# A graph layer on one Trainium2 core: the transposed attention tile in pairs of columns, stored in 256-byte pieces

## The chip, the cores and the metric

The kernel runs on one core of one Trainium2 chip. The metric is the device time of one execution in microseconds (us); the table below gives the median of three runs. Profiles come from one further execution under the hardware profiler. TensorE (PE) multiplies matrices, VectorE (DVE), ScalarE (ACT) and GpSimd (POOL) do the rest, and SyncE (SP) issues every transfer. All transfers go into one hardware queue, q1, which is served by 16 DMA engines.

## The reference

A layer norm with ReLU gives `h` (4096 x 256). Then two steps of a graph layer run over two adjacency matrices: the given one, and one made from `h` by attention, of which each row keeps only its largest probabilities, up to a mass of 0.9.

```python
def _top_p_attention(X, W1, W2, W3):
    logits = (X @ W1.T @ W2.T) @ (X @ W3.T).T
    probs = jax.nn.softmax(logits, axis=-1)
    idx = jnp.argsort(-probs, axis=-1)
    sp = jnp.take_along_axis(probs, idx, axis=-1)
    keep_sorted = jnp.cumsum(sp, axis=-1) - sp < 0.9
    mask = zeros(probs.shape, bool).at[rows, idx].set(keep_sorted)
    A = probs * mask
    return A / A.sum(-1, keepdims=True)

h = relu(layernorm(x))
R = (adj + I) / row sums
Z, Xf, Xa = 0, h, h
for n in range(2):
    A = _top_p_attention(Xa, W1, W2, W3)
    Xf = R @ Xf
    Xa = A @ Xa
    Z = Z + Xf @ U1[n].T + Xa @ U2[n].T
out = x + layernorm(h + Z) * ln_g + ln_b
```

## The kernel before

The 4096 rows are cut into 32 tiles of 128. For each of the two steps (`n`) the program runs bodies `b` from -3 to 33; in a body every engine works on several tiles at once, each at another stage. `G = n * 32 + b` numbers the tiles of both steps, and 64 of them pass. There is no scheduler: the order of each engine is the order in which its `body` is written, and engines meet only in semaphores.

One tile's way, by engine:

- TensorE multiplies the logits (L571, L572) in four pieces of 1024 columns into `psL`. VectorE takes them into `E` (L1099, three buffers), ScalarE exponentiates in place (L757).
- ScalarE and GpSimd search a threshold over three rounds of sums (L713, L720, L451 to L482). VectorE lists what lies below it into `M` (L891, two halves), finds the largest of these in segments (L898) and ranks them (L908 and after), which gives the smallest value that is kept, `ekeep`. `keep` (L975, two halves) sets everything below it in `E` to zero.
- Some rows need more work. Each sets a flag in `flag_a`; a transpose brings the 128 flags onto a few partitions (L1195), `gather_blocks` and `gather_all` (L948, L952) reduce them to one number, and `gathered` (L956) loads it into a register for the branch. Before the change the first `keep` stands ahead of the gather and the second behind the load.
- In the next body VectorE transposes the tile in blocks of 32 x 32 from `E` to `M` (`turn`, L1092), a half of 2048 columns at a time. `M` is both the list's buffer and the transpose's, so the list of the next tile waits until the half is stored (`m_stored`, L1153, L1184).
- The blocks lie 32 partitions by 32; to get the full transpose, partition group `b` and column group `a` must trade places. SyncE does that through memory: `store_turned` (L349) writes a half of `M` to `t_s`, one transfer of 128 rows of 8 KB; `load_turned` (L359) reads it back into `AT`, four transfers of 32 partitions, each row made of four pieces of 2 KB. The load waits for `m_stored` and for the attention that read `AT` before.
- TensorE multiplies `AT` with `XA` (`attention`, L611), again a half at a time: 16 column groups, each a weight load and a product, which the trace shows as 32 of each. In `AT` the 128 weights of a column group lie 16 elements apart.

Between these TensorE multiplies the given adjacency (`adjacency`, L588, L592), eight pieces of 4 matrices a body, four ahead of the first attention half and four behind the second. In step 0 it also projects the finished tile for step 1 (L631 to L650) and ScalarE copies out (L786); in step 1 VectorE adds up the result (L1115) and GpSimd normalises it.

SyncE's order in a body decides much: first `pieces(...)`, adjacency pieces into a ring of 6, each of which waits until TensorE has used the piece six before it (`adj_used`); then store 0, store 1, load 0, load 1 of the transposed tile; then further pieces and the small transfers.

Of the kernel before, what the change touches and what calls it, by code (L numbers as in the profile page):

```python
# [8 lines left out]
AX = mybir.AxisListType.X  # L9
# [5 lines left out]
P = 128  # L15
# [29 lines left out]
def adj_preln_kernel(nc, x_d, adj_d, w1_d, w2t_d, w3t_d, u1t_d, u2t_d, g_d, b_d, out_d):  # L45
# [20 lines left out]
    with ExitStack() as ctx:  # L66
# [12 lines left out]
        z_s = scratch("z_s", (NT, P, D))  # L79
        t_s = scratch("t_s", (2, 2, 4, P // 4, 4, 512))  # L80

# [110 lines left out]
        step_ready = [sem(f"step_ready{i}") for i in range(2)]  # L192
        thr_ready = sem("thr_ready")
        turned = sem("turned")
        al_ready = sem("al_ready")
# [99 lines left out]
        def _(sp):  # L295
# [47 lines left out]
            def store_turned(G, h):  # L343

                sp.wait_ge(turned, 2 * G + h + 1)
                if G >= 2:

                    sp.wait_ge(at_in[h][G % 2], 64 * (G // 2))
                sp.dma_start(t_s[G % 2, h].rearrange("b c a x -> (b c) (a x)"),  # L349
                             M[:, h * HALF:(h + 1) * HALF]).then_inc(m_stored[h], 16)  # L350

            def load_turned(G, h):

                sp.wait_ge(m_stored[h], 16 * (G + 1))
                if G > 0:

                    sp.wait_ge(attn_read, 2 * (G - 1) + h + 1)
                for a in range(4):
                    sp.dma_start(AT[32 * a:32 * a + 32, h * HALF:(h + 1) * HALF].rearrange("c (b x) -> c b x", b=4),  # L359
                                 t_s[G % 2, h, :, :, a, :].rearrange("b c x -> c b x")).then_inc(at_in[h][G % 2], 16)  # L360

# [165 lines left out]
        def _(pe):  # L527
# [67 lines left out]

            lhs = AT[:, :].rearrange("p (h m j) -> p h j m", h=2, j=CH)

            def attention(n, t, h):

                G = n * NT + t  # L600
                pe.wait_ge(at_in[h][G % 2], 64 * (G // 2 + 1))
                if h == 0:
                    if n == 0 and t > 0:
                        pe.wait_ge(mixed_ready, t)
                    elif n == 1 and t == 0:
                        pe.wait_ge(v_in, 16)
                    elif n == 1:
                        pe.wait_ge(h_done, t)
                for j in range(CH):
                    jt = h * CH + j  # L610
                    last = nc.tensor.matmul(psA[:, 0:D], lhs[:, h, j], XA[:, jt, 0:D],  # L611
                                            start=(jt == 0), stop=(jt == NT - 1))
                last.then_inc(attn_read, 1)
# [179 lines left out]
        def _(v):  # L793
# [156 lines left out]
            def gather_all():  # L950

                V.tensor_reduce(anyi[0:1, 0:1], anyf[0:1, :], AX, ALU.max)  # L952

# [133 lines left out]

            turned_to = M[:, :].rearrange("p (h a r j) -> p h j a r", h=2, a=4, j=CH)

            def turn(G, h):  # L1090

                V.transpose(turned_to[:, h], E[G % 3][:, h * HALF:(h + 1) * HALF].rearrange(  # L1092
                    "p (j a r) -> p j a r", j=CH, a=4)).then_inc(turned, 1)

# [7 lines left out]
            def body(n, b):  # L1102
# [47 lines left out]
                if tile(b):  # L1150
                    if G > 0:

                        v.wait_ge(m_stored[0], 16 * G)  # L1153
                    else:
# [27 lines left out]
                if tile(b):  # L1182
                    if G > 0:
                        v.wait_ge(m_stored[1], 16 * G)  # L1184
                    list_below(G, 1)
# [9 lines left out]
                    V.transpose(flag_b[:], flag_a[:])  # L1195
                    keep(G, ekeep, 0)
                    fence()
                    gather_blocks()
                    fence()
                    gather_all()  # L1200
                    fence()
                    flag = gathered()
                    keep(G, ekeep, 1)
                    with v.If(flag > 0):
# [41 lines left out]
```

## Time and profile before

| | before |
|---|---|
| median of 3 runs | 2838.84 us (2835.29 to 2841.28) |
| profiled execution | 2839.54 us |
| its span, first to last instruction | 2837.8 us |
| PE, DVE, ACT, POOL busy | 85%, 82%, 65%, 36% of the span |
| mean granted TensorE clock | 0.925 of full |
| transfers | 458.02 MB, DMA engines busy some 55% of the span |
| stores of the transposed tile | 128 of 1024 KB, median 5.2 us from issue to landing |
| loads of it | 512 of 256 KB, median 6.9 us |

The times of the rows further down are us from the span's start; step 0's bodies run from about 160 to 1390, step 1's from about 1520 to the end. An idle time in brackets is the engine's wait ahead of a row, with what ended it. SPq rows are SyncE's issues, whose length includes waits inside a group. The share of busy time alone does not tell which engine sets the pace, since two of them stand above 80%.

### The profile page before, as it was taken

The page shows a single profiled execution, that of the slowest core. Times are in us where ns is not written, and L with a number is a line of the kernel's source. Part 1 is how long each engine was busy: PE and PEld are TensorE (multiplying, and loading weights), DVE is VectorE, ACT ScalarE, POOL GpSimd, SP SyncE. Part 2 cuts the span into 40 slices and gives each one's busy share as a digit, 9 for nine tenths or more (in the row PEclk, how much of TensorE's full clock was granted, in tenths as well). Part 3 has the DMA queues.
Part 4 walks back from the last instruction along what each step waited for, and adds up shares of the span by engine and source line. Part 5 has one row for each costly group of instructions (what it writes and reads, how often), then busy time and mean ns, then how long its engine had stood idle before and what let it go on. Part 6 is the DMA issues. An engine that isn't in the chain of part 4 may idle for free.

```text
span 2837.8 us, 37241 instructions
## 1 busy us (share of the span) xinstructions
PE 2403.3 (85%) x10308; PEld 2102.4 (74%) x10308; DVE 2313.1 (82%) x5462; ACT 1843.6 (65%) x1331; POOL 1008.8 (36%) x2952
## 2 busy tenths in 40 slices
PE   5679999999999999999786888878688888988644
PEld 3568888888888888887675777777578777877544
DVE  5388888888888888888528888898888888888884
ACT  3777787777776777775168666766467766676540
POOL 0232222222222232222014544545355544555352
PEclk9799999999999999999897999989799999999877
DMA  4245665566655665556653665565455565556434
GB/s 153 74 138 161 184 192 161 165 172 189 177 172 154 182 195 170 166 162 181 197 177 101 186 189 157 153 178 167 120 159 156 174 193 170 165 157 183 122 91 113
DMA packets 227822, 458.02 MB, mean 161 GB/s; under 512 B 24224, under 2 KB 79072, under 8 KB 211104
## 3 DMA queue, kind: packets, MB, share of 16 engines
q1 hardware_dynamic: 227488, 454.62, 55.0%
q14 instruction: 253, 2.07, 0.2%
q8 instruction: 81, 1.33, 0.2%
HBM read 297.24 MB, written 157.29 MB: 160 GB/s over the span
## 4 chain that ended last, share of the span: by engine, by line
issue 42%; PE 19%; POOLq 11%; DMA 10%; DVE 10%; DVEq 5%; POOL 3%; SPq 1%
PE psA L611 12%; POOLq L444 11%; DMA AT<-t_s 5%; PE psR L592 5%; DVEq L798 4%; DMA t_s<-M 4%; DVE cand L898 2%; DVE M L891 2%; DVE M L1092 1%; SPq L359 1%; DVE E L1099 1%; POOL thr L478 1%; POOL frac L454 1%; POOL frac L459 1%; POOL walk L452 1%
## 5 line engine op out<-in xcount | busy, mean ns | idle before, releaser
L611 PE MATMUL psA<-XA,AT 128*128 128x256 f32 x4096 | 1019.5, 411 | 274.4 <-DMA AT<-t_s 274.4
L611 PEld LDWEIGHTS psA<-XA,AT 128*128 128x128 f32 x4096 | 960.2, 306 | 338.7 <-DMA AT<-t_s 299.9
L713 ACT ACTIVATE sink<-E,thr 128x4096 uint8<-128x4096 f32 x192 | 712.3, 3710 | 183.4 <-DVE thr L876 110.2
L720 ACT ACTIVATE sink<-E,thr 128x4096 uint8<-128x4096 f32 x192 | 712.2, 3710 | 15.0 <-issue 0.4
L1092 DVE STREAM_TRANSPOSE M<-E 128x2048 f32<-128x2048 f32 x128 | 475.5, 3715 | 43.3 <-issue 42.8
L592 PE MATMUL psR<-XA,adj 128*128 128x257 f32 x2048 | 464.3, 381 | 0.0
L592 PE MATMUL psR<-XB,adj 128*128 128x256 f32 x2048 | 459.6, 383 | 2.3 <-DMA adj<-adj_dram 2.3
L592 PEld LDWEIGHTS psR<-XB,adj 128*128 128x128 f32 x2048 | 394.3, 193 | 59.1 <-DMA adj<-adj_dram 2.7
L592 PEld LDWEIGHTS psR<-XA,adj 128*128 128x128 f32 x2048 | 388.3, 191 | 57.9
L757 ACT ACTIVATE E<-E,negmax 128x4096 f32<-128x4096 f32 x64 | 236.9, 3702 | 274.1 <-DVE negmax L1143 274.1
L465 POOL TENSOR_TENSOR walk<-power 128x2 f32<-128x2 f32 x192 | 84.2, 438 | 849.2 <-ACT power L728 849.2
L891 DVE SCALAR_TENSOR_TENSOR M<-E,thr 128x2048 f32<-128x2048 f32 x130 | 305.1, 2347 | 81.4 <-POOL thr L482 55.2
L1099 DVE TENSOR_SCALAR_CACHE_REDUCE E<-psL 128x1024 f32<-128x1024 f32 x256 | 308.8, 1219 | 70.3 <-PE psL L572 57.4
L898 DVE MAX8 cand<-M 128x8 f32<-128x256 f32 x1040 | 352.0, 411 | 4.7
L975 DVE SCALAR_TENSOR_TENSOR E<-E,small 128x2048 f32<-128x2048 f32 x130 | 302.9, 2331 | 47.4 <-issue 47.4
L571 PE MATMUL psL<-K,qt 128*128 128x512 f32 x512 | 232.7, 454 | 73.4 <-DVE E L1099 65.5
L451 POOL TENSOR_TENSOR frac<-ssum,slope 128x2 f32<-128x2 f32 x192 | 93.6, 487 | 551.4 <-ACT sink L720 551.3
L786 ACT ACTIVATE xa_t<-psA,al 128x256 f32<-128x256 f32 x32 | 15.2, 474 | 313.4 <-PE psA L611 313.4
L572 PE MATMUL psL<-K,qt 128*128 128x512 f32 x512 | 208.3, 407 | 0.0
L571 PEld LDWEIGHTS psL<-K,qt 128*128 128x128 f32 x512 | 100.5, 196 | 110.6 <-DVE E L1099 82.9
L572 PEld LDWEIGHTS psL<-K,qt 128*128 128x128 f32 x512 | 100.7, 197 | 19.5
L908 DVE MAX8 order<-cand 128x8 f32<-128x128 f32 x325 | 95.1, 293 | 20.2 <-issue 1.4
(159 smaller groups left out, 2175.0 us busy)
## 6 DMA issues: line engine op xcount, KB each, us to landing
adj<-adj_dram SPq DMA_DIRECT2D x512, 256.0 KB, 3.3
t_s<-M SPq DMA_DIRECT2D x128, 1024.0 KB, 5.2
AT<-t_s SPq DMA_DIRECT2D x512, 256.0 KB, 6.9
qt<-q_s SPq DMA_DIRECT2D x64, 128.0 KB, 9.4
XB<-x_dram SPq DMA_DIRECT2D x4, 1024.0 KB, 9.6
z_s<-z_t SPq DMA_DIRECT2D x32, 128.0 KB, 7.9
q_s<-kq_t SPq DMA_DIRECT2D x32, 128.0 KB, 7.5
v_s<-v_t SPq DMA_DIRECT2D x32, 128.0 KB, 7.4
```

The source lines that it names most:

```text
L444: pool.drain()
L571: nc.tensor.matmul(o, qt[:, t % 2, 0, :], K2[:, lo:lo + 512], start=True, stop=False)
L572: last = nc.tensor.matmul(o, qt[:, t % 2, 1, :], K2[:, lo:lo + 512], start=False, stop=True)
L592: last = nc.tensor.matmul(psR[:, 0:w], adj[:, j % RING, k * P:(k + 1) * P], X_adj[:, jt, :], start=False, stop=(jt == NT - 1))
L611: last = nc.tensor.matmul(psA[:, 0:D], lhs[:, h, j], XA[:, jt, 0:D], start=(jt == 0), stop=(jt == NT - 1))
L713: nc.scalar.activation(sink[:], E[G % 3][:], ACT.Relu, bias=thr[p], scale=-1.0, accum_out=rsum[p])
L720: nc.scalar.activation(sink[:], E[G % 3][:], ACT.Sign, bias=thr[p], scale=-1.0, accum_out=ssum[p]).then_inc(sums_ready[role], 1)
L891: V.scalar_tensor_tensor(M[:, c], e[:, c], thr[p], e[:, c], ALU.is_le, ALU.mult, accum_out=below2 if half else below)
L898: V.max(cand[:, 8 * s:8 * s + 8], M[:, s * w:(s + 1) * w])
L975: V.scalar_tensor_tensor(e[:, c], e[:, c], least, e[:, c], ALU.is_ge, ALU.mult, accum_out=kept[half][G % 4])
L1092: V.transpose(turned_to[:, h], E[G % 3][:, h * HALF:(h + 1) * HALF].rearrange("p (j a r) -> p j a r", j=CH, a=4)).then_inc(turned, 1)
L1099: V.tensor_scalar(E[G % 3][:, c * LC:(c + 1) * LC], psL[:, c % 2, :], -1.0, None, ALU.mult, ALU.min, accum_out=cmin[G % 4][:, c:c + 1]).th ...
```

## The change

`t_s` gets another shape, and with it four places change together. The transpose writes its columns in pairs: of a partition's 2048 columns of a half, 64 neighbours now hold 32 rows by 2 column groups, where 512 held 32 rows by 16. The weights of a column group then lie 2 elements apart. The store becomes four transfers of 32 partitions in pieces of 64 elements (256 bytes), and the load four transfers of 32 partitions with rows of 8 KB in one piece. The counts that wait on `m_stored` grow from 16 to 64 a tile. Apart from that, the flag is gathered ahead of both keeps; instead of the pipeline drain (`fence`) ahead of the register load a semaphore, `flag_ready`, stands.

```diff
-        t_s = scratch("t_s", (2, 2, 4, P // 4, 4, 512))
+        t_s = scratch("t_s", (2, 2, P // 4, 4, CH // 2, 4, 64))
...
-                sp.dma_start(t_s[G % 2, h].rearrange("b c a x -> (b c) (a x)"),
-                             M[:, h * HALF:(h + 1) * HALF]).then_inc(m_stored[h], 16)
+                for b in range(4):
+                    sp.dma_start(t_s[G % 2, h, :, :, :, b, :].rearrange("c a j x -> c (a j) x"),
+                                 M[32 * b:32 * b + 32, h * HALF:(h + 1) * HALF].rearrange("c (j x) -> c j x", x=64)
+                                 ).then_inc(m_stored[h], 16)
...
-                sp.wait_ge(m_stored[h], 16 * (G + 1))
+                sp.wait_ge(m_stored[h], 64 * (G + 1))
...
-                    sp.dma_start(AT[32 * a:32 * a + 32, h * HALF:(h + 1) * HALF].rearrange("c (b x) -> c b x", b=4),
-                                 t_s[G % 2, h, :, :, a, :].rearrange("b c x -> c b x")).then_inc(at_in[h][G % 2], 16)
+                    sp.dma_start(AT[32 * a:32 * a + 32, h * HALF:(h + 1) * HALF],
+                                 t_s[G % 2, h, :, a].rearrange("c j b x -> c (j b x)")).then_inc(at_in[h][G % 2], 16)
...
-            lhs = AT[:, :].rearrange("p (h m j) -> p h j m", h=2, j=CH)
+            lhs = AT[:, :].rearrange("p (h i m j) -> p h i j m", h=2, i=CH // 2, j=2)
...
-                    last = nc.tensor.matmul(psA[:, 0:D], lhs[:, h, j], XA[:, jt, 0:D],
+                    last = nc.tensor.matmul(psA[:, 0:D], lhs[:, h, j // 2, j % 2], XA[:, jt, 0:D],
...
-            turned_to = M[:, :].rearrange("p (h a r j) -> p h j a r", h=2, a=4, j=CH)
+            turned_to = M[:, :].rearrange("p (h a i r j) -> p h i j a r", h=2, a=4, i=CH // 2, j=2)
...
-                        v.wait_ge(m_stored[0], 16 * G)
+                        v.wait_ge(m_stored[0], 64 * G)
...
                     V.transpose(flag_b[:], flag_a[:])
+                    fence()
+                    gather_blocks()
+                    fence()
+                    gather_all().then_inc(flag_ready, 1)
                     keep(G, ekeep, 0)
-                    fence()
-                    gather_blocks()
-                    fence()
-                    gather_all()
-                    fence()
+                    keep(G, ekeep, 1)
+                    v.wait_ge(flag_ready, G + 1)
                     flag = gathered()
-                    keep(G, ekeep, 1)
```

On SyncE, in a body of step 0, the adjacency pieces, the transposed tile's way out and in, and the pieces behind it. Before:

```order
L319 DMA adj<-adj_dram 128x512 [waits adj_used] x4
L349 DMA t_s<-M 128x2048 [waits turned] x2
L359 DMA AT<-t_s 32x4x512 [waits attn_read,m_stored0]
L359 DMA AT<-t_s 32x4x512 x3
L359 DMA AT<-t_s 32x4x512 [waits attn_read,m_stored1]
L359 DMA AT<-t_s 32x4x512 x3
L319 DMA adj<-adj_dram 128x512 [waits adj_used] x4
```

The same place now:

```order
L320 DMA adj<-adj_dram 128x512 [waits adj_used] x4
L351 DMA t_s<-M 1024x1x64 [waits turned]
L351 DMA t_s<-M 1024x1x64 x3
L351 DMA t_s<-M 1024x1x64 [waits turned]
L351 DMA t_s<-M 1024x1x64 x3
L362 DMA AT<-t_s 32x2048 [waits attn_read,m_stored0]
L362 DMA AT<-t_s 32x2048 x3
L362 DMA AT<-t_s 32x2048 [waits attn_read,m_stored1]
L362 DMA AT<-t_s 32x2048 x3
L320 DMA adj<-adj_dram 128x512 [waits adj_used] x4
```

Two issues have become eight, of 1024 pieces each; the loads keep their number and their place behind both stores.

On VectorE, at the end of a body, from the flag to the branch (`small` holds one-column values, `anyi` the flag's number). Before:

```order
L1193 SCALAR_TENSOR_TENSOR flag_a<-small 128x1
L1195 STREAM_TRANSPOSE flag_b<-flag_a 128x32
L975 SCALAR_TENSOR_TENSOR E,kept<-E,small 128x2048
L948 TENSOR_REDUCE small<-flag_b 1x1 x4
L952 TENSOR_REDUCE anyi<-small 1x1
L956 TENSOR_LOAD anyi
L956 ISA x2
L975 SCALAR_TENSOR_TENSOR E,kept<-E,small 128x2048
L1204 COMPARE_AND_BRANCH
```

The same place now:

```order
L1196 SCALAR_TENSOR_TENSOR flag_a<-small 128x1
L1198 STREAM_TRANSPOSE flag_b<-flag_a 128x32
L951 TENSOR_REDUCE small<-flag_b 1x1 x4
L955 TENSOR_REDUCE anyi<-small 1x1
L978 SCALAR_TENSOR_TENSOR E,kept<-E,small 128x2048 x2
L959 TENSOR_LOAD anyi [waits flag_ready]
L959 ISA x2
L1207 COMPARE_AND_BRANCH
```

The five small reductions have moved ahead of the first keep, and the register load behind the second.

## Rows read from the trace of the kernel before

**Rows 1.** The page's head: the span and the number of instructions.

```profile
span 2837.8 us, 37241 instructions
```

**Rows 2.** Waits, bodies of step 0, then 1: total us, times, longest.

```profile
PE psA L611 <- DMA AT<-t_s: 44.3, 30, 3.1
...
PE psA L611 <- DMA AT<-t_s: 218.8, 31, 29.1
...
DVE M L891 <- DMA t_s<-M: 25.8, 23, 2.0
```

**Rows 3.** Timeline of SyncE's issues, step 0: start us, us, what, count.

```profile
840.06 4.80 SPq L349 DMA_DIRECT2D t_s<-M  x2
845.19 5.74 SPq L359 DMA_DIRECT2D AT<-t_s  x8
...
872.84 6.20 SPq L319 DMA_DIRECT2D adj<-adj_dram  x4
879.14 4.70 SPq L349 DMA_DIRECT2D t_s<-M  x2
```

**Rows 4.** Timeline of TensorE, the same body.

```profile
854.30 7.42 PE L611 MATMUL psA<-XA,AT 128*128 128x256 f32 x32 [0.92 <-DMA AT<-t_s]
863.41 7.22 PE L611 MATMUL psA<-XA,AT 128*128 128x256 f32 x32
...
875.03 3.65 PE L592 MATMUL psR<-XA,adj 128*128 128x257 f32 x16
```

**Rows 5.** Timeline of SyncE and TensorE in step 1.

```profile
2116.32 2.08 SPq L349 DMA_DIRECT2D t_s<-M  x2
...
2156.61 0.84 SPq L349 DMA_DIRECT2D t_s<-M  x2
...
2130.50 9.38 PE L611 MATMUL psA<-XA,AT 128*128 128x256 f32 x32 [5.88 <-DMA AT<-t_s]
```

**Rows 6.** Timeline of VectorE around the transposes, step 0, then step 1.

```profile
834.58 3.75 DVE L1092 STREAM_TRANSPOSE M<-E 128x2048 f32<-128x2048 f32 x1 [0.63 <-issue]
...
2104.05 2.35 DVE L975 SCALAR_TENSOR_TENSOR E<-E,small 128x2048 f32<-128x2048 f32 x1 [0.70 <-issue]
...
2107.05 3.71 DVE L1092 STREAM_TRANSPOSE M<-E 128x2048 f32<-128x2048 f32 x1 [0.64 <-issue]
...
2121.64 2.35 DVE L891 SCALAR_TENSOR_TENSOR M<-E,thr 128x2048 f32<-128x2048 f32 x1 [0.83 <-DMA t_s<-M]
```

**Rows 7.** Stretches: engines' busy us, then granted clock, DMA share, GB/s.

```profile
1.90:2.20 0.30, 0.00 (x0) 0.00 (x0) 0.00 (x0) 0.10 (x1) 0.00 (x0) 1.00 0.72 162
...
811.00:818.00 7.00, 6.05 (x30) 5.21 (x29) 6.72 (x20) 6.55 (x7) 3.66 (x12) 1.00 1.06 223
803.50:807.50 4.00, 4.00 (x20) 3.50 (x19) 3.79 (x8) 3.92 (x4) 0.82 (x4) 1.00 0.99 418
820.00:821.00 1.00, 1.00 (x6) 1.00 (x6) 1.00 (x5) 1.00 (x1) 0.00 (x0) 1.00 1.05 404
...
2126.00:2134.00 8.00, 3.50 (x8) 2.84 (x9) 7.55 (x25) 6.07 (x3) 5.83 (x16) 0.62 1.06 228
```

**Rows 8.** Groups by form, step 0, then step 1: busy us, mean ns, idle.

```profile
L611 PE MATMUL psA<-XA,AT 128*128 128x256 f32 x1920 | 450.6, 394 | 44.3 <-DMA AT<-t_s 44.3
L592 PE MATMUL psR<-XA,adj 128*128 128x257 f32 x1891 | 425.5, 379 | 0.0
...
L611 PEld LDWEIGHTS psA<-XA,AT 128*128 128x128 f32 x1920 | 434.9, 304 | 62.4 <-DMA AT<-t_s 56.4
...
L611 PE MATMUL psA<-XA,AT 128*128 128x256 f32 x1664 | 437.8, 428 | 139.2 <-DMA AT<-t_s 139.2
```

**Rows 9.** SyncE between the steps (timeline); store issues: min, median, max ns.

```profile
1432.02 0.38 SPq L406 DMA_DIRECT2D XA<-v_s  x1
1432.45 11.06 SPq L408 DMA_DIRECT2D wkq<-ln_g_dram  x1
...
L349 SPq DMA_DIRECT2D t_s<-M x128: 319/371/1609, 164.5 to 2799.0; - x128
```

More of the change, by code:

```diff
@@ L193, in adj_preln_kernel @@
         thr_ready = sem("thr_ready")
+        flag_ready = sem("flag_ready")
         turned = sem("turned")
@@ L950, in gather_all @@
             def gather_all():
-                V.tensor_reduce(anyi[0:1, 0:1], anyf[0:1, :], AX, ALU.max)
+                return V.tensor_reduce(anyi[0:1, 0:1], anyf[0:1, :], AX, ALU.max)
             def gathered():
@@ L1086, in slow @@
                 v.nop()
-            turned_to = M[:, :].rearrange("p (h a r j) -> p h j a r", h=2, a=4, j=CH)
+            turned_to = M[:, :].rearrange("p (h a i r j) -> p h i j a r", h=2, a=4, i=CH // 2, j=2)
             def turn(G, h):
                 V.transpose(turned_to[:, h], E[G % 3][:, h * HALF:(h + 1) * HALF].rearrange(
-                    "p (j a r) -> p j a r", j=CH, a=4)).then_inc(turned, 1)
+                    "p (i j a r) -> p i j a r", i=CH // 2, j=2, a=4)).then_inc(turned, 1)
             def take_logits(n, t, c):
@@ L1183, in body @@
                     if G > 0:
-                        v.wait_ge(m_stored[1], 16 * G)
+                        v.wait_ge(m_stored[1], 64 * G)
                     list_below(G, 1)
@@ L1195, in body @@
                     V.transpose(flag_b[:], flag_a[:])
-                    keep(G, ekeep, 0)
                     fence()
@@ L1199, in body @@
                     fence()
-                    gather_all()
-                    fence()
+                    gather_all().then_inc(flag_ready, 1)
+                    keep(G, ekeep, 0)
+                    keep(G, ekeep, 1)
+                    v.wait_ge(flag_ready, G + 1)
                     flag = gathered()
-                    keep(G, ekeep, 1)
                     with v.If(flag > 0):
```

## The prediction, made before the changed kernel ran

> **What bounds the kernel now.** The profiled execution took 2839.54 us, its span is 2837.8 us [rows 1], and the median of the three runs is 2838.84 us, so the sum can be made on the span and needs no correction. TensorE and VectorE are both busy over 80% of the span, so busy time names no bound. I therefore read next who waits for whom. In step 0 TensorE waited in 30 bodies for the transposed tile (AT<-t_s), 44.3 us; in step 1 in 31 bodies, 218.8 us, and there VectorE waited 23 times for the store of that tile, 25.8 us in all [rows 2]. TensorE waits for almost nothing else, and always at the same place, so I followed what that transfer itself had waited for.
>
> In step 0 SyncE sits in its adjacency pieces until 879.04 (872.84 + 6.20), because a piece may be loaded only when TensorE has used the one six before it; TensorE ends those matmuls at 878.68 (875.03 + 3.65). Only then, at 879.14, comes the store of the first half [rows 3, 4]. One body earlier the store was issued at 840.06, the first load of AT at 845.19, and the attention's first half began at 854.30, 14.24 us after the store, having waited 0.92 us [rows 3, 4]. This closes a ring: attention, both halves (854.30 to 870.6) → adjacency → SyncE → store → load → next attention. Once round it is 879.14 − 840.06 = 39.08 us. VectorE does not set the start of it: its transpose of the first half had ended at 834.58 + 3.75 = 838.33, 1.7 us before the store was issued [rows 3, 6]. In step 1 the same ring is 2156.61 − 2116.32 = 40.29 us, 14.18 us of it from store to attention, and the transpose had ended at 2110.76, 5.6 us before its store [rows 5, 6]. So in both steps **the ring through the store and the load of the transposed tile sets the body**, and what lengthens that leg is paid in full; what shortens VectorE's work is not.
>
> **The change part by part.** *The store.* A half (1,048,576 bytes) now leaves as one transfer of 8 KB rows over 128 partitions. Such transfers alone fill 803.5 to 807.5 at 418 GB/s with all DMA engines busy [rows 7], which makes 2.51 us a half. It becomes four transfers of 32 partitions in 256-byte pieces. No store of 256-byte pieces stands in the trace, but two rows bear on it. The weights that come in with 256-byte pieces at the start moved 162 GB/s with 0.72 of the engines' time, 225 GB/s at full use: 4.66 us a half. And the loads of AT, which are transfers of 32 partitions already, run at 223 GB/s with the engines full, while adjacency pieces of the same 2 KB over 128 partitions run at 404 [rows 7]; at 223 a half takes 4.70 us. Both give 4.7, so I take 4.7: +2.2 us a half. The low end is no extra cost (2.51); the high end is both limits one after the other, 4.7 + 2.2 = 6.9.
>
> Of the second of these rows, the Trainium skill ("SBUF — State Buffer", Door 1: The DMA port swizzle) says that partitions 0 to 31 reach 8 of 16 ports, with an asymptote near 218 GB/s, and that two transfers can't be fused to reach all; the 223 against 404 GB/s of [rows 7] agrees for loads, and no run here shows a store. It speaks against splitting the store by 32 partitions.
>
> *Both halves count.* SyncE issues store 0, store 1, then load 0, all into one queue, and in step 1 store 1 follows store 0 at once (two issues from 2116.32). Load 0's bytes therefore wait for both halves: 2 × 2.2 = +4.4 us. In step 0 store 1 used to wait for its transpose; with the first store not earlier than now it will stand ready, so +4.4 there too.
>
> *SyncE.* Six more store issues a body at about 0.4 us (median 0.37 [rows 9]) are 2.4 us; load 0 must wait for the first half to land anyway, 5.13 us after its issue now [rows 3] and some 7.3 then, which covers them. But a transfer with many pieces also holds the queue: after the load of XA in 1 KB pieces the next issue took 11.06 us [rows 9]. The loads may then be issued a little late; I take 0.5 us, with 0 and 2 as ends. If the cover is gone, it is the 2.4.
>
> *The loads* go from 2 KB pieces to 8 KB rows, still 32 partitions each. Ends: as now (4.7 a half) and the store's present rate (2.51, −2.2 us). The 404 against 223 GB/s at equal length says that partitions decide, so I take no gain.
>
> *The attention's weights* are now read at a step of 2 elements and not 16. A weight load there takes 304 ns [rows 8]; the matmuls, one per 450.6/1920 = 235 ns, against 425.5/1891 = 225 ns for adjacency, are what counts: at most 64 × 10 ns = 0.6 us a body; I take 0.4.
>
> *VectorE.* The transposes write at the same finer step: 3.71 us each now [rows 6], and the product over as many columns takes 2.35 us, so between 0 and 2 × 1.4 = 2.7 us a body. The flag's gather ahead of both keeps saves at most the 0.70 us in front of the second keep and costs at least nothing [rows 6]. The new wait on flag_ready has behind it only the branch and the next transpose. All this lies beside the ring; I cost it at nothing where the ring decides, and at −3 us in the some 7 bodies of step 1 where it doesn't (31 waits of TensorE against 24, about the number in which VectorE is early enough to wait for the store [rows 2]). The price of a later store on VectorE itself, about 2.2 us more wait ahead of the list [rows 6], is covered by its 1.7 to 5.6 us of slack plus the longer ring.
>
> The Trainium skill (same page, the box on SBUF cachelines) says that an access wants two hits in each 16-byte line; that is what "two by two" gives fp32, and by it the transposes would come to the 2.35 us end. No run here shows it, and the sum stays what it is, since VectorE is not the ring.
>
> *The clock.* In step 1 TensorE stood idle for 5.88 us ahead of the attention at 2130.50 [rows 5]. From 2126 to 2134 the granted clock is 0.62 on average, so part of it at the lower level of 1.2 GHz; from 811 to 818 in step 0 it is 1.00, 2.4 GHz [rows 7]. The first half of that attention takes 9.38 us [rows 5] where step 0's takes 7.42 [rows 4]. Over a body: 437.8/1664 = 263 ns a matmul against 235 [rows 8], 64 × 28 ns = 1.8 us. With 0.9 + 4.9 us of waiting step 0 will be where step 1 is: +1.8 us.
>
> **The sum.** Step 0: 4.4 + 0.5 + 1.8 − 0.4 = +6.3 us, by 30 bodies, 189 us. Step 1: 4.4 + 0.5 − 0.4 = +4.5 us by 24 bodies, 108 us. The last tile of each step passes the longer leg once more: 2 × 4.9 = 10 us. The 7 other bodies: −21 us. Together +286 us: 2839.5 + 286 = 3125 us.
>
> **The rivals.**
> (a) *Short writes cost double.* If a 256-byte piece written to memory takes twice what the same piece costs on the way in, a half takes 9.4 us: 2 × 4.7 more in each of 54 bodies, +508, about 3630 us. For it: nothing in the trace, since every store here is of 512 bytes or more. Against it: only that loads of 256 bytes show no such cost. The Trainium skill ("DMA: Bandwidth & Descriptors", Specifications) names 512 B as the least transfer for line rate and says that below it the engines read, modify and write; no run here shows a store below it.
> (b) *Length decides the loads.* If 8 KB rows come in at the store's present rate, the leg gets 2.2 us back: +2.3 a body and half of the clock's price, 30 × 3.2 + 24 × 2.3 + 2 × 2.7 − 21 = 136, about 2975 us. Against it stands the row of 404 against 223.
> (c) *Faster.* The same as (b), and the pieces on the way out don't cost either, because one partition's 256-byte pieces are neighbours on the chip's side and go out as one. Then the leg shrinks by 2.2 us; step 0 gains only its 0.92 us of waiting and 0.4, step 1 up to 2.6; 30 × 1.3 + 24 × 2.6 + 21 = 122, about 2718 us. It decides where a half costs less than 3.6 us on the way out (2 × (3.6 − 2.51) = 2.2).
> (d) *No change*: the store's cost and the load's gain cancel, or VectorE is the ring after all and its gain meets the longer leg.
>
> **How the numbers follow.** Forecast 0.58, (a) 0.15, (b) 0.12, (c) 0.11, (d) 0.04. Faster by over 0.2% (what a measurement here can tell from none): 0.11; within it 0.04; slower 0.85. The forecast's own ends: no late issue and 4.7 give about 3095; 6.9 a half adds 4.4 by 54, 3360; a store between 2.5 and 4.7 leads down to (b). The range 2920 to 3480 takes in these, (b) and the milder part of (a), and leaves out (c), (d) and the doubled price.
>
> **What would show it.** Right: store 0 to first load of AT from 5.1 to over 7 us; store to attention from 14.2 to about 19; TensorE's wait for AT from 263 to some 500 us; a lower granted clock in step 0; DMA at about 220 GB/s with full engines over both stores. Wrong: these stay where they were; the loads run over 300 GB/s; or VectorE, with shorter transposes, waits for nothing and the body follows it down.

## The result and the profile after

The changed kernel takes 2966.35 us (2962.57 to 2969.0) against 2837.89 us for the kernel before: 1.0451 of it, 95% interval 1.0433 to 1.0469. It is slower, by 128 us, where 286 us were forecast. The profiled execution took 2969.0 us, its span is 2967.2 us. Two rows of the page of the kernel after, the costliest group and the transposes (line, engine, operation, tiles, count | busy us, mean ns of one | idle us before and its releaser):

```profile
L614 PE MATMUL psA<-XA,AT 128*128 128x256 f32 x4096 | 1042.5, 418 | 412.6 <-DMA AT<-t_s 412.6
...
L1095 DVE STREAM_TRANSPOSE M<-E 128x2048 f32<-128x2048 f32 x128 | 295.7, 2310 | 7.3 <-issue 2.1
```

TensorE waits 412.6 us for the transposed tile, where the page of the kernel before has 274.4. A transpose takes 2.31 us, where it took 3.75 and 3.71 [rows 6].

The waits after, in two stretches that leave out the ends of the steps, step 0 (160 to 1400 us) and then step 1 (1600 to 2900 us): who waited, for what, total us, times, longest.

```profile
DVE E L1102 <- PE psL L575: 130.3, 28, 6.2
...
DVE M L894 <- POOL thr L485: 124.0, 28, 4.8
PE psA L614 <- DMA AT<-t_s: 114.6, 29, 5.3
...
PE psA L614 <- DMA AT<-t_s: 241.6, 30, 17.3
...
DVE M L894 <- DMA t_s<-M: 82.4, 26, 4.2
```

VectorE, which is done sooner, now waits in step 0 for TensorE's logits and for the threshold, 254 us in all, where in the same stretch before it waited 39 us for the threshold: what it gained there, it stands idle for. Taken over the whole of each step, TensorE's wait for the tile grew from 52.7 to 128.6 us in step 0 and from 221.7 to 284.0 us in step 1.

One body of step 0 in the timeline after, SyncE's issues and then TensorE, the counterpart of [rows 3, 4] (start us, us, what, count, idle before):

```profile
849.27 8.09 SPq L351 DMA_DIRECT2D t_s<-M  x8
857.78 4.86 SPq L362 DMA_DIRECT2D AT<-t_s  x8
...
886.75 6.20 SPq L320 DMA_DIRECT2D adj<-adj_dram  x4
893.05 7.03 SPq L351 DMA_DIRECT2D t_s<-M  x7
```

```profile
865.74 10.03 PE L614 MATMUL psA<-XA,AT 128*128 128x256 f32 x32 [3.79 <-DMA AT<-t_s]
```

And one body of step 1 in the same timeline, the counterpart of [rows 5], with TensorE:

```profile
2439.92 8.20 SPq L351 DMA_DIRECT2D t_s<-M  x8
2448.22 4.73 SPq L362 DMA_DIRECT2D AT<-t_s  x8
...
2483.03 8.84 SPq L351 DMA_DIRECT2D t_s<-M  x8
```

```profile
2456.48 9.96 PE L614 MATMUL psA<-XA,AT 128*128 128x256 f32 x32 [8.27 <-DMA AT<-t_s]
```

The ring is still there: SyncE's adjacency pieces end at 886.75 + 6.20 = 892.95, and the store follows at 893.05. Once round it is 893.05 − 849.27 = 43.78 us in step 0 (39.08 before) and 43.11 us in step 1 (40.29 before). The leg from store to attention is 16.47 us (14.24 before) and 16.56 us (14.18 before). Its two parts moved against each other: from the store to the first load 5.13 → 8.51 us in step 0, from that load to the attention 9.11 → 7.96 us.

What each step gained or lost is in the first store issue of its first and of its last tile. Before, then after, from the timeline of SyncE's stores:

```profile
164.50 0.33 SPq L349 DMA_DIRECT2D t_s<-M  x1
...
1389.59 0.38 SPq L349 DMA_DIRECT2D t_s<-M  x1
...
1519.92 0.33 SPq L349 DMA_DIRECT2D t_s<-M  x1
...
2794.70 0.32 SPq L349 DMA_DIRECT2D t_s<-M  x1
```

```profile
161.11 0.65 SPq L351 DMA_DIRECT2D t_s<-M  x1
...
1482.83 0.56 SPq L351 DMA_DIRECT2D t_s<-M  x1
...
1612.21 0.60 SPq L351 DMA_DIRECT2D t_s<-M  x1
...
2922.55 0.56 SPq L351 DMA_DIRECT2D t_s<-M  x1
```

Step 0: 1321.72 against 1225.09 us, +96.6 us over 31 bodies. Step 1: 1310.34 against 1274.78, +35.6 us. What lies outside the two is 2.8 us shorter; together that is the 129.4 us by which the span grew.

### The profile page after: what moved, and what is told of

The parts are those of the page before. It is cut to its first block, busy times and chain, and to the rows that moved or that the text cites. A ratio compares the mean times of both kernels' runs of the same rounds, so it can differ in the third digit from the quotient of the medians.

```text
span 2967.2 us, 37561 instructions
## 1 busy us (share of the span) xinstructions
PE 2412.8 (81%) x10308; PEld 2035.1 (69%) x10308; DVE 2140.1 (72%) x5462; ACT 1842.4 (62%) x1331; POOL 1058.5 (36%) x2952
## 4 chain that ended last, share of the span: by engine, by line
issue 42%; PE 22%; POOLq 10%; SPq 9%; DMA 6%; DVE 6%; POOL 3%; DVEq 2%
PE psA L614 15%; POOLq L447 10%; SPq L351 7%; PE psR L595 6%; DMA AT<-t_s 5%; SPq L362 2%; DVEq L801 2%; DVE cand L901 1%; DVE M L894 1%; PE psL L574 1%; PE psL L575 1%; POOL thr L481 1%; DVE E L978 1%; POOL frac L457 1%; POOL frac L462 1%
## 5 line engine op out<-in xcount | busy, mean ns | idle before, releaser
L614 PE MATMUL psA<-XA,AT 128*128 128x256 f32 x4096 | 1042.5, 418 | 412.6 <-DMA AT<-t_s 412.6
L614 PEld LDWEIGHTS psA<-XA,AT 128*128 128x128 f32 x4096 | 885.9, 218 | 562.8 <-DMA AT<-t_s 438.3
L468 POOL TENSOR_TENSOR walk<-power 128x2 f32<-128x2 f32 x192 | 73.7, 384 | 940.5 <-ACT power L731 940.5
L1095 DVE STREAM_TRANSPOSE M<-E 128x2048 f32<-128x2048 f32 x128 | 295.7, 2310 | 7.3 <-issue 2.1
L454 POOL TENSOR_TENSOR frac<-ssum,slope 128x2 f32<-128x2 f32 x192 | 87.4, 455 | 543.3 <-ACT sink L723 543.2
L474 POOL TENSOR_SCALAR walk<-walk,spread 128x1 f32<-128x1 f32 x192 | 112.9, 588 | 35.0 <-issue 35.0
```

Source lines behind the costliest of these rows:

```text
L614: last = nc.tensor.matmul(psA[:, 0:D], lhs[:, h, j // 2, j % 2], XA[:, jt, 0:D], start=(jt == 0), stop=(jt == NT - 1))
```

## The experiments

Means over bodies in this section are taken over the bodies of tiles 2 to 27 of step 0 and, where step 1 is named, of its tiles 13 to 25 (45 to 57 over both steps); by them the body went from 39.76 to 43.11 us in step 0 and from 39.94 to 42.30 us in step 1.

**What the 32 partitions cost.** The kernel before, its store split into four, its rows still of 8 KB (the counts that wait on `m_stored`, 64 and not 16 a tile, are left out here):

```diff
-                sp.dma_start(t_s[G % 2, h].rearrange("b c a x -> (b c) (a x)"),
-                             M[:, h * HALF:(h + 1) * HALF]).then_inc(m_stored[h], 16)
+                for b in range(4):
+                    sp.dma_start(t_s[G % 2, h, b].rearrange("c a x -> c (a x)"),
+                                 M[32 * b:32 * b + 32, h * HALF:(h + 1) * HALF]).then_inc(m_stored[h], 16)
```

> The kernel before with one thing changed: the store of a half goes out as four transfers of 32 partitions, rows of 8 KB as ever; layout, loads, transposes and flag as before. Theory (32 partitions alone limit a store to some 220 GB/s, as they do the loads): a half takes 4.7 us and not 2.5, store 0 to first load grows from 5.2 to 7.5 to 8.3 us, and the time comes to 2940 to 2990, about where the changed kernel is, a little above it since the transposes stay long. Rival (only the 256-byte pieces cost): 8 KB rows pass at 418 GB/s whatever the partitions, store to load stays 5.2 to 5.6, time 2835 to 2850.

Measured: 2980.87 us, 1.0527 of the kernel before (1.0489 to 1.0565). The split alone, with nothing that VectorE or TensorE could gain by, costs 148 us, more than the whole change. The time is in the theory's range; store 0 to first load, 7.0 us in the mean, is under it, and so is the price of a half, as the rates below show.

**What the 256-byte pieces cost.** The change without the split: pairs and the flag as in the changed kernel, but one store of 128 partitions in 256-byte pieces, and the loads in 256-byte pieces. Only the new transfers are shown; the shape of `t_s` and the counts change with them:

```diff
+                sp.dma_start(t_s[G % 2, h].rearrange("j p x -> p j x"),
+                             M[:, h * HALF:(h + 1) * HALF].rearrange("p (j x) -> p j x", x=64)).then_inc(m_stored[h], 16)
...
+                    sp.dma_start(AT[32 * a:32 * a + 32, h * HALF:(h + 1) * HALF].rearrange("c (j x) -> c j x", x=64),
+                                 t_s[G % 2, h, 8 * a:8 * a + 8].rearrange("i (b c) x -> c (i b) x", b=4)).then_inc(at_in[h][G % 2], 16)
```

> The changed kernel with the other half of the price alone: the store of a half is one transfer of 128 partitions again, but in 256-byte pieces (and the loads take 256-byte pieces too, still 32 partitions). Theory (a 256-byte piece costs an engine 18 ns, so length alone makes 4.6 us of a half too): store 0 to load about 8 us, time 2940 to 2990. Rival (only the partitions cost): a half takes 2.5 us, store to load 5.2, the time falls to 2830 or below.

Measured: 2859.79 us (2841.68 to 2862.91), 1.0084 (1.006 to 1.0107), between the two expectations. This is not the price of the pieces alone: the kernel also has the shorter transposes and the early flag, which save time, and the run above has neither. The rates show what either costs.

The rates behind the two runs are rows of the stretches view: the stretch, its us, the busy us of PE, PEld, VectorE, ScalarE and GpSimd, the granted clock, the DMA share and GB/s. Both halves' stores of one body of step 1, in the kernel before, in that with the split, in that with the pieces, and in the changed kernel:

```profile
2119.00:2122.00 3.00, 3.00 (x16) 2.64 (x15) 1.98 (x8) 1.48 (x1) 0.00 (x0) 1.00 1.03 434
```

```profile
2441.00:2448.00 7.00, 6.51 (x31) 5.38 (x29) 4.52 (x14) 3.99 (x3) 0.84 (x2) 1.00 0.99 281
```

```profile
2425.00:2432.00 7.00, 6.58 (x31) 5.46 (x29) 4.14 (x13) 3.99 (x3) 1.22 (x1) 1.00 1.27 291
```

```profile
2442.00:2450.00 8.00, 6.21 (x29) 5.13 (x27) 4.35 (x11) 3.99 (x3) 2.29 (x2) 1.00 0.97 235
```

At these rates a half of 1,048,576 bytes takes 2.42 us (before), 3.73 (split), 3.60 (pieces) and 4.46 us (both). One cause alone costs 1.31 or 1.18 us a half, both together 2.04: most of both is paid, though less than their sum of 2.49.

**What the flag is worth alone.** The kernel before with the flag's gather moved ahead of both keeps, and nothing else:

```diff
-                    keep(G, ekeep, 0)
...
-                    gather_all()
-                    fence()
-                    flag = gathered()
+                    gather_all().then_inc(flag_ready, 1)
+                    keep(G, ekeep, 0)
                     keep(G, ekeep, 1)
+                    v.wait_ge(flag_ready, G + 1)
+                    flag = gathered()
```

> The kernel before with the flag's gather ahead of both keeps and nothing else. Theory (the ring over TensorE, SyncE, store and load sets the body, VectorE has 2 to 6 us of slack): at most the few bodies of step 1 in which VectorE is late gain, 2825 to 2840. Rival (VectorE's own length sets the body): 0.6 to 1.3 us less in each of 62 bodies, 2760 to 2800.

Measured: 2803.94 us, 0.9905 (0.9878 to 0.9932), 29 us faster. That lies between the two theories: VectorE is not off the ring everywhere. Most of it comes in step 0, whose body falls from 39.76 to 38.99 us; step 1's falls from 39.94 to 39.68.

**The shorter transposes alone.** The kernel before with the transposes written in pairs, transfers and weights as they were. TensorE then multiplies columns in another order than they lie in, so from step 1 on the kernel works on other values: its one execution took 10104.94 us, with bodies of 270 us in step 1. It is read in step 0 alone, where the granted clock is 0.99 as before:

```diff
-            turned_to = M[:, :].rearrange("p (h a r j) -> p h j a r", h=2, a=4, j=CH)
+            turned_to = M[:, :].rearrange("p (h a i r j) -> p h i j a r", h=2, a=4, i=CH // 2, j=2)
...
-                    "p (j a r) -> p j a r", j=CH, a=4)).then_inc(turned, 1)
+                    "p (i j a r) -> p i j a r", i=CH // 2, j=2, a=4)).then_inc(turned, 1)
```

> The kernel before, in which the transposes alone write in pairs of columns; stores, loads, weights and flag as before, so TensorE multiplies the columns in another order than they lie in, and step 1 works on other values. Step 0 is what is read. Theory now (in step 0 the ring runs through VectorE's second transpose: store 1 is issued the moment that transpose ends, and load 0's bytes stand behind store 1's): transposes 3.7 to 2.3 us, store 1 about 1.4 us sooner after store 0's transpose, the body of step 0 falls from 39.8 to 38.0 to 38.8 us. Rival, the prediction's own step (VectorE is not on the ring in step 0): the body of step 0 stays 39.5 to 39.9 us.

Its timeline in step 0, SyncE, TensorE, and VectorE's second transpose:

```profile
824.38 1.76 SPq L349 DMA_DIRECT2D t_s<-M  x2
...
862.80 2.13 SPq L349 DMA_DIRECT2D t_s<-M  x2
```

```profile
837.96 7.42 PE L611 MATMUL psA<-XA,AT 128*128 128x256 f32 x32 [0.91 <-DMA AT<-t_s]
```

```profile
823.48 2.31 DVE L1092 STREAM_TRANSPOSE M<-E 128x2048 f32<-128x2048 f32 x1
```

Once round is 38.42 us and the leg 13.58 us; over the bodies of step 0 the mean is 38.67 us against 39.76. The pair of stores shows why. In [rows 3] the two stores' issues last 4.80 us, from 840.06 to 844.86, because the second transpose of that body ends only at 844.51 (its row in the kernel before stands below); here they last 1.76 us, because it ends at 825.79. The second store goes into the queue ahead of the first load, so **VectorE's second transpose is on the ring in step 0.** From the timeline of VectorE before:

```profile
840.74 3.77 DVE L1092 STREAM_TRANSPOSE M<-E 128x2048 f32<-128x2048 f32 x1
```

**Whether the length of the loads' rows matters.** The kernel before, its loads reading rows of 8 KB that lie together, without the exchange between partition groups. Its step 1 works on other values as well (one execution, 10215.7 us), and it too is read in step 0 alone:

```diff
-                    sp.dma_start(AT[32 * a:32 * a + 32, h * HALF:(h + 1) * HALF].rearrange("c (b x) -> c b x", b=4),
-                                 t_s[G % 2, h, :, :, a, :].rearrange("b c x -> c b x")).then_inc(at_in[h][G % 2], 16)
+                    sp.dma_start(AT[32 * a:32 * a + 32, h * HALF:(h + 1) * HALF],
+                                 t_s[G % 2, h, a].rearrange("c a x -> c (a x)")).then_inc(at_in[h][G % 2], 16)
```

> The kernel before, in which only the loads change: each takes rows of 8 KB that lie in one piece in memory, still into 32 partitions (so it brings the stored rows back untransposed between the partition groups, and what follows works on other values). Theory (32 partitions set the loads' rate, not the 2 KB pieces; the first loads' bytes come late because their issue is not hidden): store to attention stays 14.3 to 14.6 us in step 0 and 13.5 to 13.9 in step 1, loads at 220 to 245 GB/s, time within 0.5% of before. Rival (length decides the loads): loads above 300 GB/s, store to attention 1.5 to 2 us shorter, body of step 1 below 38.5 us.

Measured in step 0: load to attention 9.16 us in the mean against 9.34, the body 39.45 against 39.76. To the body the row length is worth next to nothing, but not to the loads themselves. The trace's packet records say when a half's bytes moved: load 0's took 4.19 us in the mean against 5.04. The leg did not fall with them, because here store 1 is issued 0.5 us later behind store 0, again when the second transpose ends, and the load's bytes stand behind it. One half's load in this run, a row of the stretches view (its columns are explained above):

```profile
849.51:853.83 4.32, 4.32 (x21) 3.15 (x21) 4.25 (x12) 3.06 (x3) 3.14 (x7) 1.00 1.02 243
```

Over longer stretches, in which loads run one behind the other, the rates differ little. Here are loads of 2 KB pieces in the kernel with the split store, of 256-byte pieces in the one with the whole store, and of 8 KB rows in the changed kernel:

```profile
2410.00:2417.00 7.00, 3.31 (x8) 2.67 (x9) 6.57 (x19) 6.82 (x3) 5.67 (x10) 0.51 1.03 225
```

```profile
2433.00:2440.00 7.00, 2.01 (x5) 1.65 (x6) 6.77 (x21) 4.05 (x3) 4.90 (x14) 0.72 1.27 233
```

```profile
2451.00:2458.00 7.00, 1.52 (x4) 1.25 (x5) 6.77 (x21) 4.70 (x3) 5.01 (x15) 0.56 1.01 234
```

225, 233 and 234 GB/s, where pieces of 2 KB over 128 partitions ran at 404 [rows 7]: over such a stretch the partitions count and the length hardly does.

**Whether SyncE's order is the ring.** The changed kernel with both stores issued ahead of the adjacency pieces:

```diff
-                pieces(first_piece[n, b] + RING)
                 if tile(b - 1):
                     store_turned(G - 1, 0)
                     store_turned(G - 1, 1)
+                pieces(first_piece[n, b] + RING)
+                if tile(b - 1):
                     load_turned(G - 1, 0)
```

> The changed kernel with one change of order on SyncE: both stores of the transposed tile stand ahead of the adjacency pieces that wait for TensorE, the loads behind them. Theory (the ring is closed by SyncE standing at those pieces until TensorE has ended the body before; the transposes are done 9 to 10 us earlier): the stores are issued as soon as the transposes end, TensorE hardly waits for AT, the body falls to 38 to 39 us in step 0 and 36 to 38 in step 1, time 2640 to 2720. Rival (the engines' own work or the DMA queue's load sets the body): the time stays within 1.5% of 2966.

Measured: 2976.94 us, 1.0507 (1.0484 to 1.0529). That theory fell as it was put: the store did leave as soon as it could, and the time did not follow. In step 0 (160 to 1400 us) the waits of this kernel have a new row:

```profile
PE psR L596 <- DMA adj<-adj_dram: 145.6, 28, 6.3
```

The adjacency pieces stand behind eight store issues that take 8 us together, and TensorE runs out of them. The body of step 0 went to 44.43 us in the mean (43.11), that of step 1 to 40.05 (42.30): one end of the queue's order was exchanged for the other.

**A finer order.** Two edits to the kernel with the whole store in 256-byte pieces. The first puts store 0 ahead of the adjacency pieces:

```diff
-                pieces(first_piece[n, b] + RING)
                 if tile(b - 1):
                     store_turned(G - 1, 0)
+                pieces(first_piece[n, b] + RING)
+                if tile(b - 1):
                     store_turned(G - 1, 1)
                     load_turned(G - 1, 0)
```

> Pairs of columns, store in one transfer of 128 partitions with 256-byte pieces (as in e7), and on SyncE store 0 alone ahead of the adjacency pieces, then the pieces, store 1, both loads. Theory (the wait at the pieces is what holds store 0 back by 6.6 us in step 0 and 9.0 in step 1, and the stores put ahead in e4 held the pieces up, since both stores and eight issues stood there): store 0 starts at its transpose's end without making TensorE wait for adjacency; body 38 to 39.5 us in step 0, 36.5 to 39 in step 1, time 2680 to 2780. Rival (SyncE only passes the wait on, pieces come late again): TensorE waits for adjacency as in e4, time 2830 to 2980.

Measured: 2713.68 us, 0.9583 (0.9567 to 0.9599).

The second puts load 0 ahead of store 1 as well:

```diff
-                pieces(first_piece[n, b] + RING)
                 if tile(b - 1):
                     store_turned(G - 1, 0)
-                    store_turned(G - 1, 1)
+                pieces(first_piece[n, b] + RING)
+                if tile(b - 1):
                     load_turned(G - 1, 0)
+                    store_turned(G - 1, 1)
                     load_turned(G - 1, 1)
```

> As e10, but load 0 also ahead of store 1: store 0, pieces, load 0, store 1, load 1. Theory (load 0's bytes stand behind store 1's in one queue): store 0 to attention falls by the 3.6 us of a half against e10, and the second half's load comes later by less than the first half's attention takes; time 10 to 60 us under e10. Rival (the second half's load is what comes late): TensorE's wait moves to the second half, time as e10 or above.

Measured: **2691.79 us, 0.9497 (0.9482 to 0.9513)**, faster than both kernels of the case. SyncE's timeline in step 0, and the waits of TensorE for the tile in step 0:

```profile
838.12 0.37 SPq L350 DMA_DIRECT2D t_s<-M  x1
838.53 4.19 SPq L320 DMA_DIRECT2D adj<-adj_dram  x4
843.47 4.23 SPq L360 DMA_DIRECT2D AT<-t_s  x4
847.80 1.99 SPq L350 DMA_DIRECT2D t_s<-M  x1
```

```profile
PE psA L613 <- DMA AT<-t_s: 23.0, 18, 3.2
```

The first store leaves at 838.12, when its transpose is over; TensorE's wait for the tile in step 0 falls to 23.0 us, from 71.1 in the same kernel with the old order and 114.6 in the changed kernel. The next two runs give the kernel before the same order, first alone and then with the flag's gather (edit as above):

> The kernel before with SyncE's order of e11 and nothing else: store 0, adjacency pieces, load 0, store 1, load 1. Theory (the ring through SyncE is cut; then VectorE, whose body is some 3.4 us longer than with short transposes, and TensorE set the pace): body of step 0 38 to 39.5 us, of step 1 37.5 to 39.5, time 2750 to 2800. Rival (the gain of e11 came from the pairs): 2820 to 2840.

Measured: 2808.56 us, 0.9896 (0.9868 to 0.9925), a little less gain than was expected.

> e15 with the flag's gather ahead of both keeps. Theory (VectorE is near the pace once the ring is cut): 20 to 50 us under e15, between e11 and e15. Rival (VectorE has slack): as e15 within 10 us.

Measured: 2721.87 us, 0.9589 (0.9561 to 0.9617). Between the two lie 87 us for the same edit that was worth 29 us in the old order; 20 to 50 were expected. The transpose rows of their pages, before the flag's move and after it, have the reason in the last column:

```profile
L1093 DVE STREAM_TRANSPOSE M<-E 128x2048 f32<-128x2048 f32 x128 | 475.0, 3711 | 44.9 <-issue 44.4
```

```profile
L1094 DVE STREAM_TRANSPOSE M<-E 128x2048 f32<-128x2048 f32 x128 | 476.4, 3722 | 7.3 <-issue 2.1
```

The gather also takes away 44.9 − 7.3 = 38 us that VectorE stood ahead of its first transposes, 0.6 us a body, beside the 0.70 us ahead of the second keep [rows 6]: 64 × 1.3 = 83 us, nearly the 87 us measured. With the ring cut, VectorE decides and is paid in full.

**The changed kernel in the same order, and with its flag put back.** The first edit is that of the fastest run, made to the changed kernel with its four-transfer store:

> The changed kernel with SyncE's order of e11. Theory (once the ring is cut the dear store is paid only where load 0 or the list waits for it): 2700 to 2790, above e11 by what the half's 0.9 us more and eight issues cost, under before. Rival (the four transfers hold up the pieces as in e4): 2850 to 2980.

Measured: 2820.37 us, 0.9943 (0.9924 to 0.9962), less gain than expected. Its timeline of SyncE in step 0:

```profile
826.09 3.30 SPq L351 DMA_DIRECT2D t_s<-M  x4
...
835.16 7.99 SPq L351 DMA_DIRECT2D t_s<-M  x4
846.14 1.72 SPq L362 DMA_DIRECT2D AT<-t_s  x4
```

The second half's four issues, behind load 0, hold the queue for 7.99 us, where the first half's took 3.30, and its loads follow only at 846.14, 11 us after it began. With the whole store, and loads in 256-byte pieces, the same order gives 2691.79: the split takes 129 us there too. The other edit:

```diff
+                    keep(G, ekeep, 0)
...
-                    gather_all().then_inc(flag_ready, 1)
-                    keep(G, ekeep, 0)
-                    keep(G, ekeep, 1)
-                    v.wait_ge(flag_ready, G + 1)
+                    gather_all()
+                    fence()
                     flag = gathered()
+                    keep(G, ekeep, 1)
```

> The changed kernel with the flag's gather put back between the two keeps. The flag alone was worth 29 us in the kernel before (e3). Theory (in the changed kernel both transposes end 4 us and more before SyncE can issue their stores, so VectorE is off the ring): it is worth nothing here, 2960 to 2975. Rival (VectorE's length is paid in every body whatever the ring): 20 to 40 us more, 2985 to 3005.

Measured: 2977.06 us (2967.35 to 2984.31), 1.0479 (1.0443 to 1.0516). The interval covers the changed kernel's 1.0451: where the longer leg decides, the flag is worth some 8 us or nothing.

## Why the direction was right and the size was not

**The ring was right, but it had a second way in.** The body is set by attention, adjacency, SyncE, store, load and attention again. It got longer at the store, with VectorE early (it waits 124.0 us for the threshold in step 0), and store to first load went over 7 us as was said. Two pairs of runs that differ in nothing but the order of issues on SyncE, 2691.79 against 2859.79, and 2820.37 against 2966.35, confirm where the ring closes.

**The store's price was nearly right, its reason was not.** 4.7 us a half were taken, 4.46 were measured. But each of the two rows was thought to give 4.7 by itself. The short row at the start of the kernel, 162 GB/s at 0.72, was no measure for the stores: pieces of 256 bytes over 128 partitions leave at 291 GB/s, rows of 8 KB over 32 partitions at 281. It took both to come to 235.

**The step that failed first is the sum of the leg from store to attention: +4.9 us were taken (4.4 for two halves, 0.5 for a late issue, nothing for the loads), +2.07 came in step 0 and +2.67 in step 1.** The leg can be divided where the load's bytes begin and where as many have moved as a half has; the packet records of the traces give both. Means, in us (in the run with loads of 8 KB rows alone, stores and loads have equal packets and are told apart by their count):

| | store 0 to the load's first bytes | the load's first half | from there to the attention |
|---|---|---|---|
| before, step 0 | 7.63 | 5.04 | 1.87 |
| changed, step 0 | 10.29 | 4.42 | 1.90 |
| before, step 1 | 6.42 | 5.44 | 1.87 |
| changed, step 1 | 10.42 | 4.19 | 1.79 |
| split store alone, step 1 | 8.84 | 5.33 | 1.85 |
| loads of 8 KB rows alone, step 0 | 8.22 | 4.19 | 2.02 |

*The two halves* cost +4.0 us in step 1, near the 4.4, but only +2.7 in step 0: the old leg of step 0 already held 1.2 us in which store 1 waited for its transpose (with the shorter transposes alone, the first bytes come after 6.45 us there and not 7.63), and they fell away. *The loads*, for which "I take no gain" was written, gave back 0.6 us in step 0 and 1.25 in step 1. Rows of the stretches, over as many bytes as a half has from the first of load 0: before, in the kernel with the split store, and after:

```profile
2123.20:2128.80 5.60, 1.42 (x7) 0.92 (x5) 5.37 (x17) 2.25 (x4) 2.90 (x10) 0.93 0.90 191
```

```profile
2448.11:2453.36 5.25, 0.00 (x0) 0.00 (x0) 5.09 (x15) 1.74 (x1) 3.83 (x11) 0.77 0.90 210
```

```profile
2450.50:2454.60 4.10, 0.00 (x0) 0.00 (x0) 3.94 (x13) 1.37 (x1) 3.02 (x9) 0.67 1.08 258
```

One could think that the load gained because it is now issued while the stores still run, at 2448.22, some 2 us ahead of its first bytes. The kernel with the split store speaks against it: its load is issued as early (2446.05 for bytes from 2448.11) and takes 5.25 us with 2 KB pieces. So does step 0 before, where the load stood issued 2.4 us ahead in the mean and took 5.04. What goes with the shorter time is the form of the pieces: 4.19 us with 8 KB rows in the kernel before, and 4.3 to 4.4 with pieces of 256 bytes. Since those are shorter than 2 KB, it is not length as such; why 2 KB pieces take longer here, and hardly do over longer stretches, stays open.

*The late issue* came, and was larger than 0.5. The prediction had six more issues at 0.4 us and let the wait for the first half's landing cover them. SyncE's own waits, step 0 (160 to 1400 us), before and after:

```profile
SPq L359 <- DMA t_s<-M: 66.3, 53, 3.6
```

```profile
SPq L362 <- DMA t_s<-M: 10.3, 24, 0.9
```

SyncE hardly waits for the landing any more, because its eight issues take 8.2 us in the mean and end some 1.2 us after the first half has landed. That this made the leg longer is not shown: the load's bytes begin 2.0 us after its issue, behind the second half's, and in step 1 before, 1.2 us were enough. No run separates how far the issues hold the transfers back from how far the transfers hold back the issues.

**The second is "what shortens VectorE's work is not paid".** In step 0 the second store's issue waited for the second transpose, and the load stood behind it in the queue. [rows 3] had that: 4.80 us for two issues, where [rows 5] have 2.08 and 0.84. The slack of 1.7 us was taken at the first transpose alone. Transposes that are 1.44 us shorter are worth 1.1 us a body by themselves (39.76 to 38.67), and the flag is worth 29 us. In the changed kernel that wait is gone, and step 0's leg grew by 2.07 us where step 1's, in which the two issues took 1.2 us in the mean against 4.1 in step 0, grew by 2.67. Rival (d) held a mild form of this.

**The clock** in step 0 cost less than the 1.8 us taken. In the stretch from 862 to 870 the granted clock is 0.67 on average, so part of it at the lower level of 1.2 GHz, where before it was 1.00 [rows 7]; the attention's first half takes 9.20 us in the mean against 7.81, +1.39. The wait was shorter than forecast, too. The attention's second half, at 1.00, went from 7.22 [rows 4] to 7.09 us, 0.13 and not the 0.4 taken for both halves.

```profile
862.00:870.00 8.00, 4.26 (x10) 3.46 (x11) 7.46 (x24) 7.68 (x6) 1.32 (x6) 0.67 0.99 219
```

**The sum with what was measured.** A body of step 0: 2.07 for the leg, 1.39 for the clock, −0.13 for the weights make +3.33 us, and +3.35 came. Step 1: 2.67, −0.21 (its first half of the attention went from 9.49 to 9.28) and −0.13 make +2.33, and +2.36 came. So these bodies grew by what the leg and the attention grew by, and by nothing else: what lengthens the ring is paid in full, as the prediction said. Step 0 as a whole: +96.6 us against 189. Step 1 up to its tile 26, whose first store is issued at 2596.29 before and 2733.85 after: +45 us over 26 bodies against 108 over 24; its last five bodies lost 10, against 21 over seven. The two ends: −3 us against +10.

The time lay in the range, in its lower part and near what rival (b) gave. A part of (b)'s mechanism is in it: (b) let 8 KB rows come in 2.2 us sooner a half, and the first half came 0.6 to 1.25 us sooner. The rest of the nearness is luck, since (b) knows nothing of the old wait in step 0 and took half of the clock's price where 1.39 us of 1.8 were paid.

**Rival (a) fell.** No short write cost double: 291 against 434 GB/s over 128 partitions is 1.5 times. The Trainium skill ("DMA: Bandwidth & Descriptors", Specifications) names a read-modify-write below 512 B; if there is one, this is all that it cost here. The Trainium skill's rule on cachelines ("SBUF — State Buffer", the box on SBUF cachelines) agrees with the transposes' 2.31 us. Its asymptote of near 218 GB/s for partitions 0 to 31 (the Trainium skill, same page, Door 1: The DMA port swizzle) lies somewhat under the loads' 225 to 234; four stores of 32 partitions issued one behind the other reached 281, well above it.

**What stays open.** What TensorE and VectorE wait for in the fastest version was not followed further. Nor was it tried whether its loads could be spread over more partitions, or what an issue of a split store waits for.

## What to carry to other kernels

An in-order issuing queue that waits is a link of the ring: for each transfer in it, ask what stands ahead of it and until when that is held, for every issue in the group and not for the first alone. A term put at nothing, like the loads here, needs a row of its own. A saving off the ring is worth nothing until the ring is cut there: the same flag edit was worth 29 us, next to nothing and 87 us in three surroundings, and the same change gave +4.5% or, with a whole store and another order of issues, −5.0%. Split a transfer over fewer partitions only where its time is covered: here that alone cost 148 us.

## What the runs showed of the hardware

- Stores of 8 KB rows fell from 434 to 281 GB/s by the split over 32 partitions, stores of 256-byte pieces over 128 partitions moved 291, and both together 235. Loads over 32 partitions ran at 225 to 234 GB/s with pieces of 256 bytes, 2 KB and 8 KB over stretches of 7 us. Stores and loads of 32 partitions are not the same case.
- A load's first half, behind the stores, took 5.0 to 5.4 us in 2 KB pieces, whether issued early or late, 4.2 to 4.4 in 8 KB rows and 4.3 to 4.4 in pieces of 256 bytes.
- A split store holds SyncE, which does nothing else in that time: two store issues of whole halves took 0.84 us in [rows 5], eight of 32 partitions 8.09 to 8.84 us in 256-byte pieces, and nearly as much, 6.75, in 8 KB rows. So the number of pieces is not the main price. Four such issues took 3.30 us at the start of a body and 7.99 behind a load, and a whole half in 256-byte pieces was issued in 0.37 us. The eight issues with 8 KB rows:

```profile
2439.21 6.75 SPq L350 DMA_DIRECT2D t_s<-M  x8
```
